# Graph attention rounds: each word step of VectorE as two instructions, each with its own signals

### Which function is being tuned?

```python
def gat(x, adj, W, a_self, a_neighs):            # layer 0, with M = adj, 4 heads of 128
    h = (x @ W).reshape(-1, H, OUT_F)
    attn_s = jnp.sum(h * a_self, axis=-1)
    attn_n = jnp.sum(h * a_neighs, axis=-1)
    scores = attn_s.T[:, :, None] + attn_n.T[:, None, :]
    scores = scores * M[None, :, :]
    scores = jnp.where(scores >= 0, scores, 0.2 * scores)
    scores = jnp.where(adj[None, :, :] > 0, scores, NEG_INF)
    attention = jax.nn.softmax(scores, axis=-1)
    return jnp.einsum('hij,jhf->ihf', attention, h).reshape(-1, H * OUT_F)

def sage(X, A, W_nb, b_nb, W_line, b_line):      # layer 1, at most 64 neighbours
    Ab = A > 0
    keep = Ab & (jnp.cumsum(Ab.astype(jnp.int32), axis=1) <= 64)
    cnt = keep.sum(axis=1, keepdims=True).astype(X.dtype)
    nb_mean = (keep.astype(X.dtype) @ X) / jnp.maximum(cnt, 1.0)
    xj = jax.nn.leaky_relu(nb_mean @ W_nb.T + b_nb)
    xi = jax.nn.leaky_relu(X @ W_line.T + b_line)
    return xi + jnp.where(cnt > 0, xj, 0.)

h = jnp.maximum(_layernorm(x, axis=-1), 0.0)
x = x + gat(h, adj, ...)
h = jnp.maximum(_layernorm(x, axis=-1), 0.0)
return x + sage(h, adj, ...)
```

### Which lines change?

The 13 target tiles of a word step are cut into seven (`m` 0 to 6, 896 columns) and six (`m` 7 to 12, 768 columns). `p_step` is two instructions, each of which signals `s_p`. TensorE waits for the first signal ahead of tile 0 and for the second ahead of tile 7, and signals `s_pe` behind tile 6 and behind tile 12, and each of VectorE's two instructions waits for the signal of its own part. All other waits on `s_p` and `s_pe` count twice as far.

```diff
--- before.py
+++ after.py
@@ -248,6 +248,8 @@
 
         BANKS = [[2, 3, 4, 0, 1], [5, 6, 7, 0, 1]]
         OWN = 3
+
+        PARTS = [(0, Q // 2 + 1), (Q // 2 + 1, Q)]
 
         def acc(r, m):
             return ps[:, BANKS[r % 2][m // TPB], (m % TPB) * FA:(m % TPB + 1) * FA]
@@ -502,7 +504,7 @@
                 if u + 2 < NT:
                     load_odd(u + 2)
                 transpose_odd(u)
-            sp.wait_ge(s_p, NT)
+            sp.wait_ge(s_p, 2 * NT)
             load_r(2)
             for g in range(2):
                 sp.wait_ge(s_od[g], Q * HALVES)
@@ -514,15 +516,15 @@
 
             load_w_line(0)
             for r in range(3, ROUNDS):
-                sp.wait_ge(s_p, (r - 1) * NT)
+                sp.wait_ge(s_p, 2 * (r - 1) * NT)
                 load_r(r)
-            sp.wait_ge(s_p, (ROUNDS - 1) * NT)
+            sp.wait_ge(s_p, 2 * (ROUNDS - 1) * NT)
             load_w_line(1)
             load_x(0, 0, s_x2)
-            sp.wait_ge(s_p, 2 * H * NT)
+            sp.wait_ge(s_p, 2 * (2 * H * NT))
             load_x(0, 1, s_x2)
             sp.dma_start(bline, b_line.rearrange("(a n) -> a n", a=1).to_broadcast([P, C])).then_inc(s_bl, HALVES)
-            sp.wait_ge(s_p, STEPS)
+            sp.wait_ge(s_p, 2 * STEPS)
 
             sp.wait_ge(s_flag, 1)
             many = sp.value_load(flag[0:1, 0:1], min_val=0, max_val=1)
@@ -801,7 +803,7 @@
                 all_banks(r - 1)
                 h, c = ORD[r]
                 if c and h < H - 1:
-                    act.wait_ge(s_pe, RND[h - 1, 1] * NT + NT)
+                    act.wait_ge(s_pe, 2 * (RND[h - 1, 1] * NT + NT))
                     for n in range(NT):
                         kh_high(h + 1, kh_order(n))
             for t in range(2 * LATE, NT):
@@ -835,7 +837,7 @@
                 relu(t // 2, t % 2, LN_A, x1_src, [(s_lo, LN_A)])
                 hn_high(t)
 
-            act.wait_ge(s_p, STEPS)
+            act.wait_ge(s_p, 2 * STEPS)
             relu(0, 0, LN_A, x1_src, [])
             hT_high(0, 0, LN_A)
             shared_banks(ROUNDS - 1)
@@ -976,12 +978,14 @@
             def p_step(r, t):
                 h, c = ORD[r]
                 i, s = t // 2, t % 2
-                if r * NT + t >= 2:
-                    dve.wait_ge(s_pe, r * NT + t - 1)
-                nc.vector.scalar_tensor_tensor(out=Pt[:, s, :], in0=R[:, r % 2, :],
-                                               scalar=words[:, 1, h, i + s * Q:i + s * Q + 1],
-                                               in1=adjT[:, i, c * CW:(c + 1) * CW, s],
-                                               op0=ALU.max, op1=ALU.mult).then_inc(s_p, 1)
+                g = r * NT + t
+                for k, (m0, m1) in enumerate(PARTS):
+                    if g >= 2:
+                        dve.wait_ge(s_pe, 2 * (g - 2) + k + 1)
+                    nc.vector.scalar_tensor_tensor(out=Pt[:, s, m0 * P:m1 * P], in0=R[:, r % 2, m0 * P:m1 * P],
+                                                   scalar=words[:, 1, h, i + s * Q:i + s * Q + 1],
+                                                   in1=adjT[:, i, c * CW + m0 * P:c * CW + m1 * P, s],
+                                                   op0=ALU.max, op1=ALU.mult).then_inc(s_p, 1)
 
             def counts(b):
 
@@ -1008,7 +1012,7 @@
                 c = ORD[rnd][1]
                 dve.wait_ge(s_cn, 6 * (c + 1))
                 FULL = OWN * TPB
-                dve.wait_ge(s_pe, (rnd + 1) * NT)
+                dve.wait_ge(s_pe, 2 * (rnd + 1) * NT)
                 if rnd:
                     dve.wait_ge(s_evs, rnd * SHARED)
                     dve.wait_ge(s_ev, rnd * OWN)
@@ -1104,7 +1108,7 @@
             many = dve.value_load(flag[0:1, 0:1], min_val=0, max_val=1)
             with dve.If(many > 0):
 
-                dve.wait_ge(s_pe, STEPS)
+                dve.wait_ge(s_pe, 2 * STEPS)
                 nc.vector.memset(c_keep8[:, N:NP], 0).then_inc(c_zero, 1)
                 nc.vector.memset(count[:, 0:1], 0).then_inc(c_zero, 1)
                 dve.wait_ge(c_zero, 2)
@@ -1304,11 +1308,12 @@
                 h, c = ORD[r]
                 i, s = t // 2, t % 2
                 fst, lst = t == 0, t == NT - 1
-                pe.wait_ge(s_p, r * NT + t + 1)
-                if c == 0:
-                    pe.wait_ge(s_ml, h * NT + t + 1)
                 high, low = (M16[h % 2][:, i + s * Q, part, :] for part in range(2))
                 for m in range(Q):
+                    if m in (0, PARTS[1][0]):
+                        pe.wait_ge(s_p, 2 * (r * NT + t) + (2 if m else 1))
+                    if c == 0 and m == 0:
+                        pe.wait_ge(s_ml, h * NT + t + 1)
                     if fst and r == 0 and m == OWN * TPB:
                         pe.wait_ge(s_rtc, 1)
                     if fst and r == 0 and m == Q - 1:
@@ -1321,7 +1326,8 @@
                                      skip_group_check=True)
                     nc.tensor.matmul(acc(r, m), p_hi, low, start=False, stop=False, skip_group_check=True)
                     ins = nc.tensor.matmul(acc(r, m), p_lo, high, start=False, stop=lst, skip_group_check=True)
-                ins.then_inc(s_pe, 1)
+                    if m + 1 in (PARTS[0][1], Q):
+                        ins.then_inc(s_pe, 1)
 
             def round_(r):
                 if r >= 2:
```

### Where does the old version spend its time?

One profiled execution on the slowest core, in us unless ns is written; L12 is line 12 of the kernel. 1 busy time (PEld: TensorE's weight loads), 2 busy tenths in 40 slices (PEclk: granted clock), 3 DMA queues, 4 the chain that ended last, 5 costly groups with the idle time before them and its releaser, 6 DMA issues.

```text
span 1052.7 us, 25017 instructions
## 1 busy us (share of the span) xinstructions
PE 1019.0 (97%) x11000; PEld 733.2 (70%) x11000; DVE 715.4 (68%) x938; ACT 255.2 (24%) x509; POOL 109.6 (10%) x97
## 2 busy tenths in 40 slices
PE   7999899998999999999999979999999999999998
PEld 5555699998999999999999934444444444444443
DVE  5787799997889999899998879999321121121122
ACT  6888655541041010401010134444000000000000
POOL 2333000010000000000000045554100000000000
PEclk8999999999999999999999989999999999999999
DMA  7888699993010000100010046665311111111111
GB/s 241 290 297 288 173 280 238 243 188 130 2 35 2 31 6 2 35 2 35 2 32 2 2 113 151 151 158 140 90 40 60 40 40 60 40 40 56 45 40 40
DMA packets 80366, 101.64 MB, mean 97 GB/s; under 512 B 52128, under 2 KB 55312, under 8 KB 80267
## 3 DMA queue, kind: packets, MB, share of 16 engines
q1 hardware_dynamic: 76523, 93.33, 31.6%
q10 hardware_dynamic: 3744, 6.82, 1.8%
HBM read 74.36 MB, written 13.68 MB: 84 GB/s over the span
## 4 chain that ended last, share of the span: by engine, by line
PE 81%; DMA 9%; ACT 4%; DVE 3%; issue 1%; SPq 1%; POOL 0%; ACTq 0%; DVEq 0%; POOLq 0%
PE ps L1403 28%; PE ps L1322 13%; PE ps L1320 12%; PE ps L1323 12%; PE ps L1225 5%; PE ps L1226 5%; PE ps L1227 5%; DMA slots<-in_adj_dram 4%; DMA adjT<-aux 3%; DVE work L981 2%; ACT slots L767 1%; ACT work L693 1%; ACT aux L693 1%; DMA work<-r_rows 0%; DMA work<-in_L_gnn_W_dram 0%
## 5 line engine op out<-in xcount | busy, mean ns | idle before, releaser
L981 DVE SCALAR_TENSOR_TENSOR work<-work,words,adjT 128x1664 f32<-128x1664 f32 x208 | 406.0, 1954 | 36.1 <-PE ps L1323 28.5
L1403 PE MATMUL ps<-slots,adjT 128*128 128x512 f16 x1352 | 294.6, 379 | 0.0
L1403 PEld LDWEIGHTS ps<-slots,adjT 128*128 128x128 fp8e4 x1352 | 130.0, 96 | 164.5
L1320 PE MATMUL ps<-work 128*128 128x129 f16 x1352 | 236.0, 220 | 8.8 <-DVE work L981 5.2
L1320 PE MATMUL ps<-slots,work 128*128 128x129 f16 x1352 | 234.6, 219 | 4.4 <-DVE work L981 3.1
L1322 PE MATMUL ps<-work 128*128 128x129 f16 x1352 | 235.9, 223 | 0.0
L1323 PE MATMUL ps<-work 128*128 128x129 f16 x1352 | 235.9, 219 | 0.0
L1322 PE MATMUL ps<-slots,work 128*128 128x129 f16 x1352 | 234.5, 223 | 0.0
L1323 PE MATMUL ps<-slots,work 128*128 128x129 f16 x1352 | 234.4, 218 | 0.0
L1183 DVE SCALAR_TENSOR_TENSOR work<-ps,rcnt,work 128x512 f32<-128x512 f32 x26 | 19.5, 751 | 232.1 <-PE ps L1403 232.1
L1320 PEld LDWEIGHTS ps<-work 128*128 128x128 bf16 x1352 | 132.5, 98 | 10.4 <-issue 6.6
(11 more groups left out here) (138 smaller groups left out, 990.5 us busy)
## 6 DMA issues: line engine op xcount, KB each, us to landing
slots<-in_adj_dram SPq DMA_DIRECT2D x25, 767.5 KB, 5.8
slots<-in_adj_dram SPq DMA_DIRECT2D x15, 896.0 KB, 5.1
aux<-in_adj_dram SPq DMA_DIRECT2D x10, 896.0 KB, 5.1
z_rows<-work ACTq DMA_DIRECT2D x26, 256.0 KB, 3.5
work<-z_rows SPq DMA_DIRECT2D x26, 256.0 KB, 2.7
aux<-in_x_dram SPq DMA_DIRECT2D x25, 256.0 KB, 4.3
work<-in_x_dram SPq DMA_DIRECT2D x25, 256.0 KB, 3.3
out_dram<-work SPq DMA_DIRECT2D x25, 256.0 KB, 2.0
```

Source lines behind the costliest of these rows:

```text
L981: nc.vector.scalar_tensor_tensor(out=Pt[:, s, :], in0=R[:, r % 2, :], scalar=words[:, 1, h, i + s * Q:i + s * Q + 1], in1=adjT[:, i, c * C ...
L1320: nc.tensor.matmul(acc(r, m), p_hi, high, start=(fst and m % TPB == 0), stop=False, skip_group_check=True)
L1403: ins = nc.tensor.matmul(ps[:, s, :], edges, y16[:, 0:H, j // 2 + j % 2 * Q, part, :], start=(j == 0 and part == 0), stop=(j == NT - 1 and ...
```

### How fast was the old version?

| what | value |
|---|---|
| median of the runs | 1057.48 us |
| the profiled execution's own time | 1054.55 us |
| its span | 1052.7 us |
| TensorE busy | 1019.0 us, 97% |
| VectorE busy | 715.4 us, 68% |
| ScalarE busy | 255.2 us, 24% |
| the word steps on VectorE (L981) | 208 instructions, 406.0 us, mean 1954 ns |
| the rounds, first to last word step | 120.3 to 604.2 us |
| chain that ended last: TensorE, DMA, ScalarE, VectorE | 81%, 9%, 4%, 3% |
| TensorE's waits for L981, in total and the longest | 8.2 us in 7 times, 3.0 us |
| TensorE's wait for a head's low part (L973) | 3.3 us, once |
| VectorE's waits for TensorE before L981 | 28.5 us in 86 times |
| VectorE's wait for a transfer of `r_rows` | 3.4 us, once, until 241.60 us |

### Faster or slower?

Change in run time: -0.59%.

The changed kernel took 1051.15 us (median of six runs, 1049.2 to 1054.02) beside 1058.52 us of the kernel before (six runs, 1052.73 to 1060.61). The ratio is 0.9941, with a 95% interval of 0.9914 to 0.9968: faster, by 0.6%.

A forecast was written before the change was run, and what follows sets the result against it. The prediction took TensorE to set the pace in the rounds. Stalls restarted sooner (3 us), refills given back earlier (2 us) and clock (0.5 us) made 5.5 us, giving 1052 us, range 1047.5 to 1056.5.

The forecast's parts named there:

- early start: After each stall in the rounds, TensorE starts at seven of thirteen tiles written, about 0.85 us sooner: 3 us in all.
- early refill: Buffer halves given back a microsecond earlier remove most idle time in the last window and three others: 2 us.
- late refills: Claimed cause of TensorE's 1.45 us idle in the last window and some 0.9 us in three other windows.
- The second instruction: VectorE's word step: about 0.13 us fixed per instruction, 1.99 us for two; at most 1 us over 52 steps, mostly hidden.
- The strongest way to the other side: Each extra mid-step signal or wait breaks TensorE's matmul stream by 0.05 us, 208 times, 10 us: 1063 us; slower given 0.06.
- The granted clock: After the stall before round two, clock 0.97; a shorter stall may save part of 1.7 us, counted as 0.5.

### Why was the prediction right, and which step of it missed?

**The time and the direction.** The prediction was 1052 us, 5.5 us faster, from TensorE's stalls in the eight rounds. Measured were 1051.15 us against 1058.52, and in a second comparison 1051.36 against 1057.17; both ratios are 0.9941, which is 6.2 us.

**The main cause.** It is TensorE's early start on the first seven of thirteen target tiles. With the early start alone (VectorE still waits for a whole buffer to be read) the kernel took 1051.01 us, ratio 0.9924 (0.99 to 0.9949), all of the gain. With the early refill alone (TensorE still waits for a whole buffer to be written) it took 1056.86 us, ratio 0.999 (0.9973 to 1.0008), no gain clear of the noise. Rounds 3 to 7, from first to last matmul, took 301.29 us before, 297.87 after, 298.35 with the early start alone and 301.31 with the early refill alone. The profiled executions agree from the moment at which a transfer lets VectorE begin round 2: from there to the end it was 811.1 and 809.8 us in two traces before, 805.9 and 806.0 in two after, 805.8 with the early start alone and 809.2 with the early refill alone.

**How it works.** Where VectorE itself comes late, a buffer that is free sooner is of no use; what TensorE waits for is the writing. In rounds 3 and 5 VectorE waits for ScalarE's high part, makes the low part, and only then the words. From the start of the low part to TensorE's next step it was 2.28 us with a word step of 1.87 us, and is 1.48 us with a first part of 1.07 us. The prediction said 0.85 us for each such stall; it is 0.80. Rounds 3 and 5 became 0.83 and 0.85 us shorter. At the other two it is the same: from the first low part of round 0 to TensorE's first step 2.47 us became 1.67, and from the start of round 2's first word step, released by a transfer, 2.10 us became 1.30.

**The step that missed.** The prediction had the early start give 3 us and the early refill 2 us, as two separate gains. It put TensorE's 1.45 us of idle time in round 7 and some 0.9 us in three other stretches down to late refills. The size was about right: round 7 gave 1.57 us, the last step of round 2 and the step in which VectorE makes the neighbour counts 0.83 us, rounds 4 and 6 0.17 us. The split was not. Either signal alone takes most of these stalls away. The step beside the counts went from 2.95 to 2.28 us with the early start alone and to 2.25 with the early refill alone; the step of round 7 beside VectorE's work for the next layer's variance went from 3.40 to 2.73 and to 2.63 us, and to 2.25 only with both. The third step of round 7 went from 2.64 to 2.24 us with the early start alone and not at all with the early refill alone. With an early start TensorE needs only the first part at the step's beginning, 0.93 us of VectorE's work sooner than both, and that gives much the same slack to later work on VectorE as an early refill does. So the two are substitutes, and their gains don't add up; only at the variance work (1.6 us in one piece) are both needed to close the stall.

The prediction also had no price for the early refill where TensorE still waits for both parts. At the start of each of rounds 3 to 7, VectorE makes the denominators of the round ahead between two word steps. TensorE's next step started 2.93 us behind that round's last matmul before, 3.06 us with the early refill alone and 2.82 us with the early start. This is why the early refill alone made rounds 4 and 6 longer by 0.18 us each, and earned nothing over rounds 3 to 7.

**The second instruction.** Its cost on VectorE was estimated at 0.13 us, 1.99 us for a pair. The trace has 1.99 us (121.81 to 123.80). The Trainium skill, "Vector Engine (DVE) Microarchitecture Reference", section 5.2, has about 75 ns for each instruction after queue overlap; the trace has more here, and the trace decides. The prediction also said that with a low part beside each word step VectorE would be over TensorE's pace by 0.01 us in the first two rounds. It was: VectorE's word steps came every 2.255 us there, TensorE's steps took 2.247. In the second trace of the change this used up a lead in round 0 (the word step started 1.40 us before TensorE's step at first and 1.20 us at the end) and cost TensorE nothing; with the early refill alone it reached TensorE, whose steps in round 1 took 2.256 us. That the larger cost is hidden is the handshake's doing: with two instructions but both waits on whole buffers the kernel took 1067.17 us (ratio 1.0074, 1.0048 to 1.01), and TensorE's plain steps 2.26 and 2.34 us in turn against 2.247. So a split with its signals left coarse would have lost 0.7%. The prediction read some 0.1 us between the end of a word step and TensorE's need for it; most of that is the handover itself, and only 0.02 to 0.03 us of it was slack.

**The strongest way to the other side.** A break of 0.05 us in TensorE's stream at each signal or wait in the middle of a step doesn't exist: a plain step took 2.247 us both before and after the change, and the rounds got shorter.

**The granted clock.** The prediction counted 0.5 us from a shorter low-clock stretch behind the stall ahead of round 2. That isn't seen: the clock from 236 to 262 us was 0.93 in both traces of before, and 0.87 and 0.93 in the two of the change. It was 1.00 once, with the early start in rounds 0 to 2 only; in that execution VectorE's wait for the transfer was 2.13 us, against 3.4 to 4.0 in those four. So the stretch may follow the transfer rather than the change, but that wasn't tested.

**What adds up and what stays open.** Shown with a fixed size are 3.42 us in rounds 3 to 7, 0.83 us at two steps of round 2 and 0.80 us at its first word step: 5.05 us. The ratio says 6.2 us, with an interval from 3.4 to 9.1, so these may be all. The 0.80 us at the start of round 0 is likely hidden: VectorE still waits 3.4 to 4.0 us for a transfer at the start of round 2 in the traces of before and after. One run speaks for more. With the early start in rounds 0 to 2 only, the kernel took 1052.34 us (ratio 0.9961, 0.9946 to 0.9976), so at least 2.5 us are earned there, more than the 1.6 us just named for round 2; where the rest of it lies wasn't settled. The first two rounds took 121.17 and 124.04 us in two traces of the kernel before, and 124.39 and 121.47 us in two of the kernel after; what of the change lies in them can't be read from single traces. Two things go with that scatter. The transfer ahead of round 2 released VectorE at 241.60 and 245.14 us, and at 246.30 and 241.41. And in the longer one of each pair the granted clock from 120 to 180 us was lower, 0.94 and 0.97 against 1.00, and round 0's first step took 4.18 and 3.69 us against 2.24. Whether one brings the other wasn't tested.

### What carries over to other kernels?

Where a producer is on the chain at a stall, signal its first half: the consumer's restart comes sooner by the time of the second half, here 0.8 us of 1.87. Giving buffers back in halves helps only where the producer waits for a buffer, and it offers much the same slack that an early start gives; so look at which of the two waits ends last at the stall before adding both. And a split makes the producer slower (0.13 us an instruction here): with less slack in the handshake than that (0.02 to 0.03 us here), the finer signals have to come with it.

### What did the runs show that I had not expected?

Adding 0.13 us to VectorE's word step, with the waits left on whole buffers, lengthened TensorE's step by 0.053 us, to 2.30 us, where I expected 2.37 and a kernel of 1080 us (1067.17 measured). With two buffers each one comes round every second step, so the delay counts once for two steps; 4.49 us became 4.60. The steps then came in pairs of 2.26 and 2.34 us.

The first two rounds, beside which the transfers of `adj` run at a DMA share of 0.84 to 1.00, scatter by 3 us between executions of the same kernel, almost half of what the change is worth, while the five rounds behind repeat to 0.03 us. The profiled execution of the changed kernel was 1054.02 us and that of the kernel before 1054.55 us: two whole spans would have shown nearly no gain, and the lengths of the later rounds showed it at once.
